# Later norms that only centre x, their deviation carried by a bias, a tanh scale and the gates, with work moved between engines in a fused Trainium2 kernel

## What was changed

- The norms ahead of the attention and the MoE only subtract the mean. The deviation enters where it is needed: in the query as a bias row times sqrt(var + eps) (the identity scaled by it on GpSimd, `spread_std`) and as an epsilon times the variance; in the router and the experts as the scale of the tanh (`lh` 1) and in the gates (`lh` 2). The FFN's norm stays as it was.
- The query's bias product comes after the other four passes of its sum, not before them.
- The table load and the tanh of z come behind the last exponentials of the scan; four scalings of the scan's input on ScalarE come later.
- In the FFN's head VectorE's rounding piece 7 comes behind the low parts of x; GpSimd's product of the keys and two scalings of the down weights come before the norm's power.
- Two copies of the keys into the stack are done by ScalarE, not VectorE.

```diff
--- before.py
+++ after.py
@@ -91,7 +91,7 @@
  const act_const pool_const zeros setup small scaled
  kv_ps kv vst kstep ksq kvar krstd kstack kT_ps kT
  wq_step wq_centred q_abs q_mag q_sum q_out q_sum_v q_out_v dnw_v dnw_half dnw_g
- lstat lvar lrstd warm xh xT_ps x_hi x_rest x_mid x_lo gu g_tanh g_a h_ff down x2 xbo xT q_ps qstep qvar qrstd qstack qstack2 qT_ps qT
+ lstat lvar lrstd lpart warm xh xT_ps x_hi x_rest x_mid x_lo gu g_tanh g_a h_ff down x2 xbo xT q_ps qstep qvar qrstd qstack qstack2 qT_ps qT
  s_ps mx less prob pT_ps pT pT_v pv o_step ctok cT_ps cT wo_ps x3
  bT_ps bT lg lg_tanh r_step gates h13 m_tanh m_a hg hT_ps hT y2 xo stored""".split()
 LOADS = ["start", "small", "dtw", "xz", "xo", "rows", "keys", "wkv", "wkvd", "kvb", "wq", "wgu0", "wgu1", "wgu2", "wdn", "wo", "wgate", "w13a", "w13b", "w2"]
@@ -222,6 +222,8 @@
         lmv = sb("lmv", [P, 2])
         lv = sb("lv", [P, 1])
         lr = sb("lr", [P, 1])
+        lh = sb("lh", [P, 4])
+        spread_std = zt[:, 0, :]
         sp_all = sp[:, :, :, :].rearrange("p a e l -> p (a e l)")
         fth, fa = (sp_all[:, i * MF * P:(i + 1) * MF * P].rearrange("p (m c) -> p m c", m=MF) for i in range(2))
         fh = pb[:, :, :, :].rearrange("p a e c -> p (a e) c")
@@ -334,7 +336,8 @@
         def _(g):
             def main():
                 yield 0
-                g.memset(mhalf[:, :], -0.5).then_inc(sem["pool_const"], 1)
+                g.memset(mhalf[:, 0:2], -0.5).then_inc(sem["pool_const"], 1)
+                g.memset(mhalf[:, 2:4], 0.5).then_inc(sem["pool_const"], 1)
                 g.memset(dA[:, :, :, :], 0.0).then_inc(sem["zeros"], 1)
                 g.memset(kst[:, :, :, :].bitcast(F32), 0.0).then_inc(sem["zeros"], 1)
                 g.memset(vst_all[:, :], 0.0).then_inc(sem["zeros"], 1)
@@ -347,7 +350,7 @@
                     c = i * (HD + 1) + HD
                     g.tensor_copy(vst[:, 1, :, c:c + 1], mask).then_inc(sem["pool_const"], 1)
                 yield T["conv"]
-                g.wait_ge(sem["pool_const"], 1)
+                g.wait_ge(sem["pool_const"], 2)
                 g.wait_ge(sem["zvar"], 1)
                 g.tensor_tensor(zr[:, :], zv[:, :], mhalf[:, 0:2], ALU.pow).then_inc(sem["zrstd"], 1)
                 for n in range(NS):
@@ -364,7 +367,12 @@
                 for i in range(3):
                     yield T[("ffn", "attn", "moe")[i]]
                     g.wait_ge(sem["lvar"], i + 1)
-                    g.tensor_tensor(lr[:, :], lv[:, :], mhalf[:, 0:1], ALU.pow).then_inc(sem["lrstd"], 1)
+                    if i == 1:
+                        g.tensor_tensor(lr[:, :], lv[:, :], mhalf[:, 2:3], ALU.pow).then_inc(sem["lrstd"], 1)
+                        g.wait_ge(sem["lrstd"], 2)
+                        g.tensor_tensor(spread_std, ident, lr[:, :].to_broadcast([P, P]), ALU.mult).then_inc(sem["lpart"], 1)
+                    else:
+                        g.tensor_tensor(lr[:, :], lv[:, :], mhalf[:, 0:1], ALU.pow).then_inc(sem["lrstd"], 1)
 
             def diagonals():
 
@@ -386,7 +394,6 @@
                     scale_du(g, n).then_inc(sem["scaled_g"], 1)
 
             def keys():
-                yield T["ffn"] + 5
                 def scaled_down(m):
 
                     i = DN_G.index(m)
@@ -397,12 +404,13 @@
 
                 def by_token(c0):
                     return row[:, c0:c0 + T2 * HD].rearrange("p (t a c) -> p t a c", t=T2, a=1).to_broadcast([P, T2, H, HD])
+                yield T["y"] + 0.5
+                g.wait_ge(sem["kstep"], 3)
+                g.tensor_tensor(kk[:, :, :, :], kk[:, :, :, :], by_token(R_KW), ALU.mult).then_inc(sem["kstep"], 1)
                 g.wait_ge(sem["scaled"], 3)
                 for m in DN_A:
                     scaled_down(m)
-
-                g.wait_ge(sem["kstep"], 3)
-                g.tensor_tensor(kk[:, :, :, :], kk[:, :, :, :], by_token(R_KW), ALU.mult).then_inc(sem["kstep"], 1)
+                yield T["ffn"] + 5
                 for m in DN_H:
                     scaled_down(m)
                 yield T["ffn"] + 6
@@ -560,13 +568,14 @@
                 a.activation(bT[:, :, :], ps[:, 0, 0:D].rearrange("p (k c) -> p k c", k=K2), ACT.Copy).then_inc(sem["bT"], 1)
                 yield T["moe"] + 4
                 a.wait_ge(sem["lg"], 1)
-                a.activation(rt[:, 0], ps[:, 1, 0:E], ACT.Tanh, scale=0.5).then_inc(sem["lg_tanh"], 1)
+                a.wait_ge(sem["lpart"], 3)
+                a.activation(rt[:, 0], ps[:, 1, 0:E], ACT.Tanh, scale=lh[:, 1:2]).then_inc(sem["lg_tanh"], 1)
                 for g in range(GROUPS):
                     yield T["moe"] + 6 + g
                     a.wait_ge(sem["h13"], g + 1)
                     if g >= NG:
                         a.wait_ge(sem["m_a"], g - NG + 1)
-                    a.activation(mth[:, g % NG, :], ps[:, GB[g % NG], 0:INTER], ACT.Tanh, scale=0.5).then_inc(sem["m_tanh"], 1)
+                    a.activation(mth[:, g % NG, :], ps[:, GB[g % NG], 0:INTER], ACT.Tanh, scale=lh[:, 1:2]).then_inc(sem["m_tanh"], 1)
                     for i, (c0, c1) in enumerate(BATCHES):
                         if g == (5, 8, GROUPS - 1, GROUPS - 1)[i]:
                             yield T["moe"] + 6.5 + g
@@ -589,7 +598,7 @@
 
             def inputs():
                 for n in SCALED_A:
-                    yield T["scan"] + T["d"] * (n - 2.5)
+                    yield T["scan"] + T["d"] * (n - 1.6)
                     scale_ready(a, n)
                     for t in range(T2):
                         a.activation(scaled_du(n)[:, t, :], duT[:, t, :], ACT.Copy, scale=bt[:, t, n:n + 1]).then_inc(sem["scaled_a"], 1)
@@ -599,7 +608,7 @@
                 a.wait_ge(sem["zstat"], 5)
                 for e in range(2):
                     a.activation(zh[:, e, :], xzs[:, e, L - OWN:], ACT.Identity, bias=zmv[:, e, 0:1], scale=zr[:, e:e + 1]).then_inc(sem["zhat"], 1)
-                yield T["scan"] + T["d"] * 12.5
+                yield T["scan"] + T["d"] * 14.9
                 table(SET_TANH)
                 a.wait_ge(sem["zhat"], 2)
                 a.activation(zt[:, :, :], zh[:, :, :], ACT.Tanh, scale=0.5).then_inc(sem["ztanh"], 1)
@@ -634,6 +643,11 @@
                 for m in DN_A:
                     a.wait_ge(*out_of(down_piece(m)))
                     a.activation(wdn[:, m, :], wdn[:, m, :], ACT.Copy, scale=gsu[:, m:m + 1]).then_inc(sem["dnw_half"], 1)
+                yield T["ffn"] + 14
+                a.wait_ge(sem["kstep"], 6)
+                a.wait_ge(sem["zeros"], 2)
+                for c in (0, 2 * HD):
+                    a.activation(kst[:, :, :, c:c + HD], kk[:, :, :, :], ACT.Copy).then_inc(sem["kstack"], 1)
                 for t in range(T2):
                     yield T["attn"] - 1 + 3.5 * t
                     a.wait_ge(sem["kT_ps"], t + 1)
@@ -652,14 +666,17 @@
                 v.wait_ge(sem["lstat"], 2 * i + 1)
                 v.bn_aggr(lmv[:, :], lst[:, :]).then_inc(sem["lstat"], 1)
                 v.wait_ge(sem["lstat"], 2 * i + 2)
-                v.tensor_scalar(lv[:, :], lmv[:, 1:2], LN_EPS, None, ALU.add).then_inc(sem["lvar"], 1)
                 if i == 0:
+                    v.tensor_scalar(lv[:, :], lmv[:, 1:2], LN_EPS, None, ALU.add).then_inc(sem["lvar"], 1)
                     v.wait_ge(*out_of(down_piece(DN_V[0])))
                     v.wait_ge(sem["small"], 3)
                     v.wait_ge(sem["scaled"], 3)
                     scaled_down(DN_V[0])
-                v.wait_ge(sem["lrstd"], i + 1)
-                v.tensor_scalar(xh[:, :], src, lmv[:, 0:1], lr[:, :], ALU.subtract, ALU.mult).then_inc(sem["xh"], 1)
+                    v.wait_ge(sem["lrstd"], 1)
+                    v.tensor_scalar(xh[:, :], src, lmv[:, 0:1], lr[:, :], ALU.subtract, ALU.mult).then_inc(sem["xh"], 1)
+                else:
+                    v.tensor_scalar(xh[:, :], src, lmv[:, 0:1], None, ALU.subtract).then_inc(sem["xh"], 1)
+                    v.tensor_scalar(lv[:, :], lmv[:, 1:2], LN_EPS, None, ALU.add).then_inc(sem["lvar"], 1)
 
             def main():
                 yield 0
@@ -776,6 +793,8 @@
                 yield T["attn"]
                 v.wait_ge(sem["x2"], 1)
                 layer_norm(1, xb[:, :])
+                v.wait_ge(sem["lvar"], 2)
+                v.tensor_scalar(lh[:, 0:1], lv[:, :], QK_EPS, None, ALU.mult).then_inc(sem["lpart"], 1)
                 v.wait_ge(sem["scaled"], 5)
                 v.wait_ge(sem["xh"], 2)
                 v.tensor_tensor(xb[:, :], xb[:, :], gbo, ALU.add).then_inc(sem["xbo"], 1)
@@ -784,7 +803,8 @@
                 v.wait_ge(sem["qstep"], 1)
                 v.tensor_reduce(qhs[:, 0, :], qsq[:, :, :], AX_X, ALU.add).then_inc(sem["qstep"], 1)
                 v.wait_ge(sem["qstep"], 2)
-                v.tensor_scalar(qhs[:, 1, :], qhs[:, 0, :], 1.0 / HD, QK_EPS, ALU.mult, ALU.add).then_inc(sem["qvar"], 1)
+                v.wait_ge(sem["lpart"], 2)
```

(24 more changed lines are left out.)

## The computation

```python
def _layernorm(x, eps=1e-05):
    m, v = mean(x), var(x)
    return (x - m) / sqrt(v + eps)

# four blocks with residuals
x = x + tanh(g_xattn[0]) * ssm(ctx, _layernorm(x))     # selective scan, 16 states, y * silu(z), z is the norm
x = x + tanh(g_ffn[0])   * ffn(_layernorm(x))          # fp8-rounded weights, silu(gate) * up, down
x = x + tanh(g_xattn[1]) * xattn(_layernorm(x), ctx)
x = x + tanh(g_ffn[1])   * moe(_layernorm(x))

# xattn: 16 heads of 16; _ln is a norm over each head
q = _ln((x @ Wq + bq).reshape(b, s, 16, 16), qn_w, qn_b)          # rsqrt(v + 1e-6)
# k and v from ctx likewise; out = (softmax(q k / 4) v, for main and dca keys) @ Wo + bo

# moe: 8 experts, top 2 by sigmoid(x gate_w) + router_bias, weights normalised, and 2 shared ones
y = (silu(x W1) * (x W3)) @ W2
```

## The kernel as it stood

| | |
|---|---|
| median of 3 runs | 124.94 us (124.9 to 125.07) |
| the profiled execution | 124.81 us |
| its span, slowest core | 122.9 us (cores 121.3 to 122.9) |
| TensorE / VectorE / ScalarE / GpSimd busy | 83% / 70% / 52% / 42% |

### Its profile

The page is one execution under the profiler, slowest core; times in us unless marked ns, Lnnn a source line. Parts: engine busy times, 40 slices in busy tenths (PEclk is TensorE's granted clock), DMA queues, the critical chain, the costliest instruction groups (busy, mean ns, idle before and its releaser), DMA issues.

```text
span 122.8 us, 1736 instructions; the slowest of 8 cores (121.3 to 122.9 us)
## 1 busy us (share of the span) xinstructions
PE 102.5 (83%) x574; PEld 79.4 (65%) x574; DVE 85.5 (70%) x187; ACT 63.7 (52%) x152; POOL 51.2 (42%) x59
## 2 busy tenths in 40 slices
PE   6998949998669775386799489499997999999991
PEld 4767527997357563254687468378996866676880
DVE  0089989999999981958999764599934428752401
ACT  4279849695669999400156162369855012241510
POOL 8709819899997996416569100000000010000000
PEclk9999997569999999779999958999999999999999
DMA  3999999940000000000039992000000000000001
GB/s 115 247 245 319 331 313 329 347 178 3 3 0 0 0 3 0 0 0 0 5 87 385 289 312 101 5 0 0 0 3 5 0 0 0 0 0 0 0 0 43
DMA packets 2904, 11.26 MB, mean 92 GB/s; under 512 B 456, under 2 KB 968, under 8 KB 2512
## 3 DMA queue, kind: packets, MB, share of 16 engines
q1 hardware_dynamic: 2752, 11.03, 28.6%
q10 hardware_dynamic: 144, 0.14, 0.4%
HBM read 11.03 MB, written 0.13 MB: 91 GB/s over the span
## 4 chain that ended last, share of the span: by engine, by line
PE 32%; DVE 31%; ACT 16%; issue 10%; DMA 5%; POOL 2%; SPq 1%; DVEq 0%; POOLq 0%; ACTq 0%
PE ps L1259 10%; PE ps L1191 6%; DVE arena L736 5%; DMA arena<-in_w_gu 5%; PE ps L1246 5%; ACT arena L491 5%; PE ps L1007 2%; DVE arena L929 2%; PE ps L1180 2%; ACT arena L588 2%; ACT diag L534 2%; DVE sp L691 1%; PE ps L1145 1%; ACT sp L595 1%; PE ps L1237 1%
## 5 line engine op out<-in xcount | busy, mean ns | idle before, releaser
L736 DVE TENSOR_TENSOR_SCAN arena<-arena,ps 128x512 f32<-128x512 f32 x16 | 18.8, 1202 | 3.1 <-ACT arena L491 2.6
L491 ACT ACTIVATE arena<-dt_sb,negA 128x255 f32<-128x255 f32 x32 | 14.4, 496 | 6.3 <-DVE arena L736 4.2
L367 POOL TENSOR_TENSOR lr<-lv,mhalf 128x1 f32<-128x1 f32 x3 | 1.9, 629 | 33.6 <-DVE lv L655 33.6
L1094 PE MATMUL ps<-pb,cst 128*128 128x256 f32 x32 | 11.8, 455 | 4.5 <-POOL pb L360 4.5
L360 POOL TENSOR_TENSOR pb<-arena,csb 128x256 f32<-128x256 f32 x16 | 14.1, 890 | 3.6 <-DVE arena L736 3.5
L1007 PE MATMUL ps<-cst 128*128 128x256 f32 x52 | 12.6, 383 | 0.0
L1259 PE MATMUL ps<-arena,xT 128*128 128x352 f32 x40 | 12.6, 461 | 0.0
L1077 PE MATMUL ps<-diag,duT 128*128 128x128 f32 x64 | 10.3, 312 | 1.1 <-DVE arena L736 1.1
L1077 PEld LDWEIGHTS ps<-diag,duT 128*128 128x128 f32 x64 | 9.5, 220 | 2.6 <-issue 2.1
L1007 PEld LDWEIGHTS ps<-cst 128*128 128x128 f32 x52 | 9.8, 195 | 1.4
L1094 PEld LDWEIGHTS ps<-pb,cst 128*128 128x128 f32 x32 | 5.6, 214 | 6.6 <-POOL pb L360 6.3
(11 more groups left out here) (203 smaller groups left out, 221.7 us busy)
## 6 DMA issues: line engine op xcount, KB each, us to landing
arena<-in_w SPq DMA_DIRECT2D x2, 1760.0 KB, 10.5
w2s<-in_w SPq DMA_DIRECT2D x1, 1792.0 KB, 17.0
arena<-in_w_gu SPq DMA_DIRECT2D x3, 512.0 KB, 10.2
arena<-in_w_dn SPq DMA_DIRECT2D x1, 768.0 KB, 12.8
kv_bias<-in_kvb SPq DMA_DIRECT2D x1, 640.0 KB, 10.7
wq<-in_w_q SPq DMA_DIRECT2D x1, 384.0 KB, 13.3
row<-in_rows SPq DMA_DIRECT2D x1, 340.0 KB, 9.8
st_in<-in_start SPq DMA_DIRECT2D x1, 289.5 KB, 3.2
```

The source lines that it names most:

```text
L491: a.activation(dA[:, n % 3, e, 1:L], dt_sb[:, e, 1:L], ACT.Exp, scale=negA[:, e, n:n + 1]).then_inc(sem["dA"], 1)
L736: v.tensor_tensor_scan(flat(hb[:, n % 3]), flat(dA[:, n % 3]), ps[:, DBU[n % 3], :], 0.0, ALU.mult, ALU.add).then_inc(sem["h"], 1)
L1094: pe.matmul(ps[:, YB, 0:D], ident, flat(pb[:, k % 3]), start=(k == 0), stop=(k == NS - 1)).then_inc(sem["yacc"], 1)
```

## Forecast, written ahead of the run

The prediction took ScalarE as the limit in the scan's last quarter, with VectorE's scan waiting 2.62 us. Its terms, -2.0 - 0.9 - 1.0 - 0.2 + 0.5 = -3.6 us, gave 121.3 us, range 120.2 to 122.7.

## Timing with the edit

The changed kernel is faster. Of its four executions two, of 323.3 and 123.72 us, were disturbed ones and do not enter the ratio; the other two took 120.56 and 120.68 us, whose own quotient, 0.9655, lies in that interval. Measured again beside a kernel before of 125.24 us it took 121.9 us, ratio 0.9756, interval 0.9692 to 0.982. The forecast was 121.3 us. So the direction was right and the gain lies between 3 and 5 us.

What follows compares the result with a forecast made beforehand.

Steps and rivals of the forecast that it cites:

- Scan's end: Last quarter of the scan: table load and z's tanh moved behind the exponentials -1.7 us, later input scalings -0.3, together -2.0.
- The failed step: From the scan's end onward: the forecast's sum kept the scan's -2.0 us and had no term for TensorE's clock.
- The charge for GpSimd: Gate and residual before the FFN: GpSimd's key product and two scalings running beside them were to cost +0.5 us.
- The power of the FFN's norm: Slower case, chance 0.04: GpSimd's queued work delays this power by 2 us, VectorE stretches, TensorE's waits turn costlier, ending at 125.4 us.
- FFN head: FFN head: with the order turned, products needing x's low parts start up to 1.7 us earlier; taken as -0.9 us.
- Key copies: End of the FFN: both key copies leave VectorE, but its subtraction waits for ScalarE and GpSimd; -1.0 us.
- Norms: Attention norm: power and addition leave x's path, key transposes hold TensorE, -0.2 us; MoE norm: behind twelve idle passes, 0.

## Looking back

### Why the gain was underestimated, and where it came from

**The main cause.** The 4.34 us by which the median core ends earlier comes from two moves of work that has nothing to do with the norms. With z's table load and tanh put back ahead of the last exponentials the median core took 2.21 us more; with the FFN's head and the key copies put back it took 2.37 us more; with the norms put back it took the same (116.00 against 116.02 us), and the norms alone on the kernel before gave a ratio of 0.9973 (0.994 to 1.0006). The two costs sum to 4.6 us, a little over the whole. Read at x before the attention, ahead of the place where the low clock stretch moves about, they are 2.50 and 1.74 us, together 4.24 of the 4.34 us.

**How far the number was off.** The forecast was a gain of 3.6 us, to 121.3 us. The median core's 4.34 us would be 120.6 us, two executions of the first measurement took 120.56 and 120.68 us, and the second measurement gave 121.9 us: all of these are inside the range. Only the ratio of the first measurement, as 119.9 us, is below it, by 0.3 us. So the gain was undersized by some 0.7 us for the reasons below, and how much of the rest is the spread between measurements is open.

**Scan's end, forecast -2.0 us: right.** The last scan ended 1.89 us earlier, and 1.72 us of that went when z's table load and tanh and the four scalings of the scan's input were put back. How the gain divides between these two was not tried. The table load (1.28 us) and the tanh (0.42 us) had stood in ScalarE's queue ahead of the exponentials that the scan waited for, 2.62 us; now they run beside the scan.

**The failed step: nothing was counted for the clock behind the scan.** The forecast took the gain at the scan's end as handed on unchanged to what follows. The way from the last scan to the product with z's gate shrank from 2.60 to 1.95 us. Before, TensorE was busy for only 0.68 of the 3.00 us ahead, and its granted clock then fell to its lower level (0.55 over 51 to 54 us). In the changed kernel it was busy for 2.37 of 3.00 us and kept the full clock. With the z part undone and five unread products put into TensorE's wait, that way came back to 1.95 us although the scan ended as late as before. So 0.65 us of the gain is the clock. The cores of one program say it too: in the kernel before, the only core with the full clock there needed 1.95 us and six others 2.69 to 2.71; in the changed kernel seven cores needed 1.95 or 1.96 us. The eighth, the slowest, needed 2.55 us at the full clock; there GpSimd ran its last three products by C in a row from 49.79 us on (2.54 us), so the clock is not the only thing that can lengthen this way. That the clock follows how busy the engine has been agrees with the Trainium skill, page "TensorE: Matmul & The Clock Gate", section "What's actually happening": the throttled state is the default, and activity releases it.

**The charge for GpSimd, forecast +0.5 us: almost none came.** The key product (1.27 us) and the two scalings of the down weights now run beside the gate and the residual. The way from the gate product to x before the FFN went from 1.52 to 1.57 us, so 0.05 us between the medians, which mix cores with the full and the low clock; at the same clock, with this GpSimd work put back to its old place, it is 1.44 us on every core, so the charge is 0.12 us. VectorE's two operations that the path is made of read PSUM and took no longer (0.42 and 0.47 us). Its rounding piece, with two inputs in SBUF, was stretched (0.83 us against 0.68), and it stands in VectorE's queue ahead of the sum: that is the 0.12 us. The power of the FFN's norm, which the forecast had feared to see delayed, was not, by luck: on core 0 GpSimd ended the scalings at 54.03 us, and the variance was ready at 54.03. What I had read off a piece with two inputs in SBUF, 1.75 us beside GpSimd's 1.45 us, does not hold for operations that read PSUM. The Trainium skill, page "SBUF — State Buffer", section "Who interferes with whom", states that split: two SBUF inputs contend with a GpSimd instruction that reads SBUF, one SBUF input outside the two-port modes does not. The trace agrees: 0.41 us for the FFN's first gate product, which reads PSUM, while GpSimd ran its 1.05 us product. One input in SBUF was no protection by itself here: the cast of the keys took 1.46 us beside a GpSimd operation and 0.41 us without, and the subtraction of the norm 0.80 and 0.41 us. Both read SBUF alone.

**FFN head, forecast -0.9 us: right in kind, too small.** The low part of x was ready 1.91 us earlier counted from x before the FFN; 0.73 us of this was lost before the last hidden value, since VectorE still had the rounding and the mean of the query weights to do before the first gate product. Net 1.18 us. Part of it I had not listed: without GpSimd's two scalings of the down weights beside it, the norm's own subtraction takes 0.41 us where it took 0.80.

**Key copies, forecast -1.0 us: too large.** Measured -0.67 us. The copies left VectorE, but the subtraction that stays there met the same GpSimd operation (1.49 us) and grew from 0.68 to 1.30 us.

**Norms, forecast -0.2 us in the attention and 0 in the MoE: the queues were rightly named, the small sizes were off.** In the attention x was centred 0.87 us earlier relative to its sum. TensorE was still at the key transposes, and the bias product (0.59 us), which had lain under the copy of x, came to the end. From the sum to the query's square on core 0: 4.45 us, with the old norm 4.50 us, and from there to the first maximum 5.64 against 5.59 us, so nothing. Ahead of the MoE the twelve idle passes of 2.75 us stood in front, and TensorE took x up 0.84 us after it was ready (94.79 against 93.95). Before, it had taken x up 0.05 us after it was ready, so the norm had still been the later of the two, and the way from the sum to the copy of x shrank from 2.96 to 2.81 us on every core: 0.15 us where the forecast had 0. In the chip's time so small a gain does not show.

**What came back behind the FFN.** At the query's square the median core was 5.38 us ahead, at the last head's sum 4.19 us, and with the 0.15 us of the MoE's norm 4.34 us. Before, the low clock stood in the query's products; after, it stands at 75 to 79 us in the scores, where TensorE is busy throughout (4.00 of 4.00 us) and every pass counts. The first gain of 1.04 us and the loss of 1.14 us fit one low stretch at two places: the one core of before without it in the query's products went from x to the square in 4.5 us and not 5.6, and a core of after without it in the scores went through the attention's inner part in 15.0 us and not 16.2.

In numbers, for the point where x before the attention is formed: scan -1.89, clock -0.65, GpSimd's charge +0.05, FFN head -1.18, key copies -0.67, together -4.34 (core by core at the same clock, the clock is -0.75 and the charge +0.12), against my -2.0, 0, +0.5, -0.9, -1.0 and -0.2 for the norms, together -3.6. The clock and the part of the charge that did not come make up more than the whole difference.

**Left open.** The kernel's time is that of the slowest core, and low stretches differ from core to core in one execution: 115.8 to 120.0 us in the traced one. The two measurements of the changed kernel, 0.9594 and 0.9756, lie further apart than their intervals. The extra stretch of the slowest core in the scan (clock 0.51 over 36 to 43 us, against 1.00 on another core) fits this: that core is 1.24 us behind the median core at the scan's end and loses another 0.6 us up to the gate product. With the norms undone, with the FFN's head and the keys undone, and with the norms alone, the slowest core of the trace likewise had a second low stretch between 32 and 43 us. Why one core of eight has it was not tried.

### What to carry to other kernels

Before pricing an operation moved off a path, look at what the next engine in line does at that moment: here both norms delivered x earlier to a queue that was still full, and gained nothing in one place and 0.15 us in the other. A table load or any work without a reader belongs behind the last operation that another engine waits for. Where TensorE idles in such a wait, look at the granted clock behind it: here the wait cost twice, 1.72 us as the wait and 0.7 us as the low clock behind it. When a slowed row is taken as the price of two engines meeting, check that the operation to be priced has its inputs in the same memory, and also what stands ahead of it in the same queue.

### What the runs showed of the hardware

A tanh of 128x176 from PSUM took 408 ns in the mean with its scale read from a column of SBUF, and 317 ns with a constant scale. It did not lengthen the MoE, which went from the copy of x to the last sum in 21.08 us both times.

In one execution of the changed kernel, of 323.3 us, TensorE alone was slow, on all eight cores (321.2 to 321.5 us), while the trace says a granted clock of 1.000. Rows of that execution's page: the product of the experts and the scan.

```profile
L1280 PE MATMUL ps<-arena,xT 128*128 128x352 f32 x40 | 46.4, 1410 | 0.0
...
L753 DVE TENSOR_TENSOR_SCAN arena<-arena,ps 128x512 f32<-128x512 f32 x16 | 19.5, 1219 | 38.1 <-PE ps L1098 23.5
```

The expert product took 1410 ns against 461 in the one of 121.8 us, 3.1 times as long; the scan's 1219 ns are what they were elsewhere (1205). So the recorded clock of 1.000 does not by itself say that the products run at full pace: their own mean has to be read beside it.
